# Image-by-image experts: residual stores later in SyncE's order, routing sums earlier, four output buffers, output loads from ScalarE

**Profile.** One profiled execution on the slowest core, in us unless ns is written; L12 is line 12 of the kernel. 1 busy time (PEld: TensorE's weight loads), 2 busy tenths in 40 slices (PEclk: granted clock), 3 DMA queues, 4 the chain that ended last, 5 costly groups with the idle time before them and its releaser, 6 DMA issues.

```text
span 2430.0 us, 56597 instructions
## 1 busy us (share of the span) xinstructions
PE 1971.1 (81%) x20204; PEld 1886.9 (78%) x20204; DVE 1615.8 (66%) x4191; ACT 1260.8 (52%) x2851; POOL 1109.7 (46%) x1463
## 2 busy tenths in 40 slices
PE   5999899898979979999999756767676788888843
PEld 5898798888879979898889656666576688878842
DVE  4576665655667757767777746656566777777765
ACT  4676443333357755666655336665656545454522
POOL 3567112321247651555565414656555755444520
PEclk9999899999979979999999878878787889998965
DMA  4332566776543326877887864555454476666779
GB/s 133 109 102 78 174 196 191 199 211 180 140 127 99 90 84 195 234 227 233 243 259 222 266 221 149 174 164 183 158 175 153 157 252 224 235 228 224 245 263 373
DMA packets 343505, 459.86 MB, mean 189 GB/s; under 512 B 85805, under 2 KB 264493, under 8 KB 341005
## 3 DMA queue, kind: packets, MB, share of 16 engines
q1 hardware_dynamic: 248032, 287.21, 39.3%
q0 software_dynamic: 42128, 100.38, 11.7%
q10 hardware_dynamic: 53073, 68.66, 8.7%
HBM read 291.86 MB, written 174.69 MB: 192 GB/s over the span
## 4 chain that ended last, share of the span: by engine, by line
PE 41%; DVE 16%; DMA 16%; ACT 11%; issue 6%; POOL 4%; SPq 3%; DVEq 2%; ACTq 1%; POOLq 1%
PE ps_y L417 13%; PE ps_a L417 7%; DMA expert_out<-e_out,e_dest 6%; PE ps L417 6%; PE ps_o L1081 5%; PE ps_b L1018 3%; DMA out<-o_out 3%; DMA e_x<-expert_in 3%; DMA patches<-rows_scratch 2%; POOL taps L2084 2%; DVE e_out L1966 2%; ACT e_act L1470 1%; DVE cat_lo L1863 1%; PE ps_tok L912 1%; POOL expert_out L2141 1%
## 5 line engine op out<-in xcount | busy, mean ns | idle before, releaser
L2141 POOL DMA_INDIRECT expert_out<-e_out,e_dest x320 | 339.1, 1060 | 416.4 <-DVE e_out L1966 352.2
L417 PE MATMUL ps_y<-cat_hi,wp 128*128 128x288 f32 x2048 | 483.3, 312 | 1.8 <-DVE cat_lo L1863 1.8
L2120 POOL DMA_DIRECT2D patches<-rows_scratch x348 | 195.3, 604 | 447.2 <-PE ps_o L1068 273.6
L2064 POOL DMA_INDIRECT expert_in<-r_ln,r_pos x288 | 291.0, 1010 | 154.8 <-issue 86.5
L417 PEld LDWEIGHTS ps_y<-cat_hi,wp 128*128 128x128 f32 x2048 | 354.8, 195 | 2.0 <-DVE cat_lo L1863 2.0
L2084 POOL TENSOR_TENSOR taps<-taps,g_rows 96x108 f32<-96x108 f32 (+3 forms) x440 | 252.9, 601 | 159.4 <-ACT g_rows L1320 155.5
L417 PE MATMUL ps_y<-cat_lo,wp 128*128 128x288 f32 x1024 | 308.0, 301 | 0.0
L1405 ACT ACTIVATE bands<-ps_b 112x288 f16<-112x288 f32 (+4 forms) x256 | 105.1, 411 | 357.4 <-PE ps_b L1018 344.4
L417 PE MATMUL ps<-w,h_hi 128*128 x1280 | 278.3, 317 | 14.3 <-DVE h_lo L1957 12.3
L417 PE MATMUL ps<-e_hi,w_now 128*128 128x256 f32 x1280 | 281.0, 303 | 10.9 <-issue 8.3
L1863 DVE SCALAR_TENSOR_TENSOR cat_lo<-ps_o,cat_hi 128x288 fp32r<-128x288 f32 (+1 forms) x576 | 227.6, 419 | 75.5 <-ACT cat_hi L1411 70.3
(11 more groups left out here) (197 smaller groups left out, 4502.2 us busy)
## 6 DMA issues: line engine op xcount, KB each, us to landing
e_x<-expert_in SPq DMA_DIRECT2D x160, 260.0 KB
o_y<-expert_out SPq DMA_DIRECT2D x48, 768.0 KB, 7.1
patches<-rows_scratch SPq DMA_DIRECT2D x160, 192.0 KB
patches<-rows_scratch SPq DMA_DIRECT2D x256, 108.0 KB
patches<-rows_scratch SPq DMA_DIRECT2D x192, 112.0 KB
x_in<-in_x SPq DMA_DIRECT2D x48, 384.0 KB, 3.6
rows_scratch<-rows_st SPq DMA_DIRECT2D x48, 384.0 KB, 4.2
r_x<-in_x ACTq DMA_DIRECT2D x72, 256.0 KB
```

What stands on the lines that cost most here:

```text
L417: mm = eng.matmul(out, lhs[p], rhs[q], start=start and n == 0, stop=stop and n == 2)
L2064: pool.indirect_dma_start(out=xs_dram, out_offset=bass.IndirectOffsetOnAxis(ap=r_pos[:, p % HELD, z, t:t + 1], axis=0), in_=r_ln[:, p % HE ...
L2120: pool.dma_start(patch_target(s, n), patch_source(m, s, n)).then_inc(patch_pooled[s % RING], 16)
L2141: pool.indirect_dma_start(out=ys_dram, out_offset=bass.IndirectOffsetOnAxis(ap=e_dest[:, i, j:j + 1], axis=0), in_=e_out[:, u, j], in_offs ...
```

**Starting point.**

| | before |
|---|---|
| median of three runs | 2439.66 us (2435.57 to 2444.89) |
| profiled execution | 2432.06 us, span 2430.0 us |
| granted TensorE clock, mean | 0.891 |
| PE busy | 1971.1 us (81%) |
| DVE busy | 1615.8 us (66%) |
| ACT busy | 1260.8 us (52%) |
| POOL busy | 1109.7 us (46%) |

**Computes.**

```python
x = x + _L0_conv_ref(_ln_c(x), ...)
t = _to_tokens(x)
t = t + _L0_ffn_ref(_ln_t(t), ...)
x = _from_tokens(t, x)
...
rw, re = jax.lax.top_k(jax.nn.softmax(logits, axis=-1), TOP_K)
rw = rw / jnp.maximum(rw.sum(-1, keepdims=True), 1e-12)
for e in range(E):
    h = jax.nn.gelu(tokens @ w1[e] + b1[e], approximate=False)
    y = h @ w2[e] + b2[e]
    out = out + combine[:, e:e + 1] * y
```

**Modification.**

- SyncE stores a residual four tiles later in its order (`+ 2` becomes `+ 6`).
- In the expert stage the ReLU and the sum of a routed block come at earlier ticks. The convolution stage keeps its ticks.
- `e_out` has four buffers and four semaphores.
- ScalarE issues the loads of the first image's outputs, SyncE those of the second.
- The two weighings of an output group stand in successive tiles; its transposes and store one tile later.
- At the start of the expert stage the biases come with the constants and are picked earlier; GpSimd stores the last six pieces of the convolution's output, where SyncE stored three of them; ScalarE does its first two tiles ahead of the waits for those stores.
- Five residuals instead of six are fetched ahead for the second image.

```diff
-EARLY = 6
+EARLY = 5
+EO = 4
...
-        e_out = sbuf(ctx, "e_out", [128, 2, S // 128, C])
+        e_out = sbuf(ctx, "e_out", [128, EO, S // 128, C])
...
+                turn = lambda first, late: {self.ticks[2 * b + first] + late: b for b in range(BLOCKS) if 2 * b + first >= 0}
+                self.relu, self.add = turn(*relu_from), turn(*add_from)
...
-        plans = (Schedule(conv_ticks), Schedule(expert_ticks))
+        plans = (Schedule(conv_ticks, (-2, 2), (-1, 1)), Schedule(expert_ticks, (-3, 1), (-3, 3)))
...
-            for n in range(18, 21):
-                store_rows_of(n // 6, n % 6)
...
-                while kept < 4 * CPAIRS and plans[1].kept(kept // 2 - CPAIRS, kept % 2) // 4 + 2 <= n:
+                while kept < 4 * CPAIRS and plans[1].kept(kept // 2 - CPAIRS, kept % 2) // 4 + 6 <= n:
                     store_residual(kept)
                     kept += 1
-                if n >= OUT_FIRST and sent < GROUPS_OUT and sent <= (n - OUT_FIRST) // 3 + OB - 2:
-                    load_outputs(sent)
-                    sent += 1
...
-                g = out_group_at(n - 2)
+                g = out_group_at(n - 3)
...
-                k = plan.slot.get(u - 2)
-                if k is not None and k % BT == 0 and k // BT + 1 < BLOCKS:
-                    relu_block(r * BLOCKS + k // BT + 1)
+                b = plan.relu.get(u)
+                if b is not None:
+                    relu_block(r * BLOCKS + b)
...
             input_hi(0)
             input_hi(1)
+            act.wait_ge(gn_dve, 18)
+            act.wait_ge(y_stored, 16 * (24 + 18))
+            act.wait_ge(y_pooled, 16 * 6)
+            for j in range(RY):
+                load_block(BLOCKS + j)
...
+                if n >= OUT_FIRST - 3 and sent < GROUPS_OUT and sent <= (n - OUT_FIRST + 3) // 3 + OB - 2:
+                    load_outputs(sent)
+                    sent += 1
...
-                k = plan.slot.get(u - 1)
-                if k is not None and k % BT == 1 and k // BT + 1 < BLOCKS:
-                    add_block(r * BLOCKS + k // BT + 1)
+                b = plan.add.get(u)
+                if b is not None:
+                    add_block(r * BLOCKS + b)
...
                 if g is not None:
-                    combine(g)
+                    weigh_first(g)
+                g = out_group_at(n - 1)
+                if g is not None:
+                    weigh_second(g)
```

More of the change, by code:

```diff
@@ L210, in build @@
         gap_two0 = sbuf(ctx, "gap_two0", [128, TOP, ITILES])
+        b1 = sbuf(ctx, "b1", [128, CC, E])
         etable0 = sbuf(ctx, "etable0", [1, 2, ETILES], I32)
@@ L221, in __init__ @@
                 self.row = sbuf(on, name + "_row", [128, 4, ETILES])
-                if name == "tables1":
-                    self.ge_b1 = sbuf(on, name + "_ge_b1", [128, ETILES, E])
         with ExitStack() as r1:
@@ L274, in build @@
             tables0 = Tables(r1, "tables0")
+        with ExitStack() as r1:
+            sbuf(r1, "first_held", [128, TP, XC])
+            bias_parts0 = sbuf(r1, "bias_parts0", [128, 2, ETILES, E])
         r_ln = sbuf(ctx, "r_ln", [128, HELD, TP, XC])
@@ L311, in build @@
         tables1 = Tables(ctx, "tables1")
+        bias_parts1 = sbuf(ctx, "bias_parts1", [128, ETILES, E])
         gate = sbuf(ctx, "gate", [128, TOP, TILES])
@@ L317, in build @@
         res_early = sbuf(ctx, "res_early", [128, EARLY, TT, C])
-        sbuf(ctx, "to_wp", [128, 2304], mybir.dt.uint8)
+        sbuf(ctx, "to_wp", [128, 1280], mybir.dt.uint8)
         w2 = sbuf(ctx, "w2", [128, E, 2, CC * C], F32R)
@@ L322, in build @@
         e_dest = sbuf(ctx, "e_dest", [128, ETILES, S // 128], I32)
-        b1 = sbuf(ctx, "b1", [128, CC, E])
         b1_of = sbuf(ctx, "b1_of", [128, 2, CC, ETILES])
@@ L386, in build @@
         y_pooled, filled, tabled, started = sems("y_pooled filled tabled started")
-        w_loaded_1, w_loaded_2, b1_loaded, b2_loaded = sems("w_loaded_1 w_loaded_2 b1_loaded b2_loaded")
+        w_loaded_1, w_loaded_2, b2_loaded = sems("w_loaded_1 w_loaded_2 b2_loaded")
         b1_steps, gate_exp, gate_steps, gate_done = sems("b1_steps gate_exp gate_steps gate_done")
@@ L392, in build @@
         h_hi_done, h_lo_done, e_second, e_out_done = sems("h_hi_done h_lo_done e_second e_out_done")
-        e_scattered = sems("e_scattered0 e_scattered1")
+        e_scattered = sems("e_scattered0 e_scattered1 e_scattered2 e_scattered3")
         o_loaded = sems("o_loaded0 o_loaded1 o_loaded2 o_loaded3")
@@ L418, in three_passes @@
             return mm
-        N_CONST = 10
+        N_CONST = 11
         UNSCALE = 1.0 / (SCALE * SCALE)
@@ L520, in build, with __init__ @@
         class Schedule:
-            def __init__(self, ticks):
+            def __init__(self, ticks, relu_from, add_from):
                 self.ticks = ticks[:SLOTS]
+                turn = lambda first, late: {self.ticks[2 * b + first] + late: b for b in range(BLOCKS) if 2 * b + first >= 0}
+                self.relu, self.add = turn(*relu_from), turn(*add_from)
                 self.slot = {u: k for k, u in enumerate(self.ticks)}
@@ L673, in _ @@
                      (before[:], a["k_before"]), (region[:], a["k_region"]), (token[:], a["k_token"]),
-                     (etiles[:], a["k_etiles"]))
+                     (etiles[:], a["k_etiles"]), (b1[:], a["b1"]))
             leave(sp)
@@ L808, in load_outputs @@
                 n = g % OB
[L809 to L815, removed]
+                if g == GROUPS_OUT:
+                    for u in range(EO):
+                        sp.wait_ge(e_scattered[u], 16 * (S // 128) * STREAM // EO)
+                sp.wait_ge(o_summed, g - OB + 1)
                 sp.dma_start(o_y[:, n].rearrange("p k z c -> p k (z c)"),
@@ L824, in _ @@
                 load_tile(n)
-            for n in range(18, 21):
-                store_rows_of(n // 6, n % 6)
-            kept, sent = 2 * CPAIRS, 0
+            kept = 2 * CPAIRS
             for n in range(EX, STREAM):
                 load_tile(n)
-                while kept < 4 * CPAIRS and plans[1].kept(kept // 2 - CPAIRS, kept % 2) // 4 + 2 <= n:
+                while kept < 4 * CPAIRS and plans[1].kept(kept // 2 - CPAIRS, kept % 2) // 4 + 6 <= n:
                     store_residual(kept)
                     kept += 1
-                if n >= OUT_FIRST and sent < GROUPS_OUT and sent <= (n - OUT_FIRST) // 3 + OB - 2:
-                    load_outputs(sent)
-                    sent += 1
+                if n == STREAM - 2 * EARLY:
+                    for u in range(2):
+                        sp.wait_ge(r_stored[u], 16 * ALL_PAIRS)
                 if n >= STREAM - 2 * EARLY and n % 2 == 0:
@@ L838, in _ @@
                     sp.dma_start(res_early[:, g].rearrange("p k c -> p (k c)"), res_dram[GROUPS_OUT + g]).then_inc(res_loaded, 16)
-            for g in range(sent, 2 * GROUPS_OUT):
+            for g in range(GROUPS_OUT, 2 * GROUPS_OUT):
                 load_outputs(g)
@@ L1449, in _ @@
             act.dma_start(w2[:].rearrange("p e z c -> p (e z c)").bitcast(F32), w_dram[1].rearrange("p e z c -> p (e z c)")).then_inc(w_loaded_2, 16)
-            act.dma_start(b1[:], a["b1"]).then_inc(b1_loaded, 16)
             group_deviation(1)
[L1452 to L1457, removed]
             def input_hi(n):
@@ L1489, in write_out, with load_outputs @@
                 act.dma_start(out_dram[r, :, :, i * TC:(i + 1) * TC], o_out[:, u]).then_inc(o_stored[u], 16)
+            def load_outputs(g):
+                n = g % OB
+                if g == 0:
+                    act.wait_ge(tabled, IMAGES * TABLE_ALL)
+                    for u in range(2):
+                        act.wait_ge(r_stored[u], 16 * ALL_PAIRS)
+                    for u in range(HELD):
+                        act.wait_ge(r_scattered[u], 16 * TP * TOP * (ALL_PAIRS // HELD))
+                    for u in range(EO):
+                        act.wait_ge(e_scattered[u], 16 * (S // 128) * ETILES // EO)
+                after(act, o_summed, g - OB + 1)
+                act.dma_start(o_y[:, n].rearrange("p k z c -> p k (z c)"),
+                              ys_dram[g * 2 * TC:(g + 1) * 2 * TC].rearrange("(k p z) c -> p k (z c)", k=TT, p=128)
+                              ).then_inc(o_loaded[n], 16)
+                act.dma_start(o_acc[:, n].rearrange("p k c -> p (k c)"), res_dram[g]).then_inc(o_loaded[n], 16)
             input_hi(0)
             input_hi(1)
+            act.wait_ge(gn_dve, 18)
[3 more added lines that the diff above has]
+                load_block(BLOCKS + j)
+            act.dma_start(b2[:].rearrange("p e c -> p (e c)"), a["b2"].partition_broadcast(128)).then_inc(b2_loaded, 16)
+            sent = 0
             for n in range(STREAM):
@@ L1499, in _ @@
                 if n == 2:
+                    relu_block(BLOCKS + 1)
                     load_block(BLOCKS + RY)
@@ L1715, in first_biases @@
             def first_biases(r):
-                one, each = tables1.ge, tables1.ge_b1
```

(41 more changed lines are left out.)

**Predicted.** The prediction took TensorE's order of work to bound the kernel after the convolution. Gains of 75 us (two waits), 10 us (output transposes) and 5 us (start), less 5 us cost, made 85 us less: 2,355 us, range 2,315 to 2,405.

**After the run.** Change in run time: -5.0%.

The changed kernel takes 2314.5 us (median of eight runs, 2309.44 to 2322.99) against 2437.24 us for the kernel before in the same comparisons: a ratio of 0.9503, 95% interval 0.948 to 0.9526, so 4.97% or 121 us less. Its profiled execution took 2319.41 us, with a span of 2317.5 us and a mean granted TensorE clock of 0.912. The two profiled executions, from which all that follows is read, differ by 112.5 us in span.

What follows compares the result with a forecast made beforehand.

Steps and rivals of the forecast that it cites:

- two waits of TensorE: Expert tiles mixed with routing: 97.7 us before routing transposes (block sums) and 77.7 us before tile transposes (loads) can go.
- Its size: Tiles mixed with the second image's routing: about 85 us estimated to go from the two TensorE waits, 75 us taken.
- TensorE's busy share of the later windows, 83%: Windows from 1400 to 1900 us: at about 83% busy, TensorE's same 343 us of work need 413 us.
- the next wait: Mixed tiles: ScalarE and VectorE do the same work in less time and become TensorE's next wait, so not all 175 us return.
- The stretch after the routing: Output transposes wait 53.1 us for VectorE's sums; asked for one tile later, with the weighing split, they may lose 10 us.
- the 343 us of the windows from 1400 to 1900 us: TensorE's busy time in these windows, 343 of 500 us, taken as the same after the change.
- The start: Start of the expert stage: ScalarE no longer waits for the convolution's stores before its first tiles, giving some 5 us.
- The price: One early residual less and ScalarE's own issues of loads cost 5 us.

**Why the prediction was right in its sign and its first causes, and 40 us short.**

The forecast was 2,355 us, range 2,315 to 2,405; the kernel takes 2314.5 us, 121 us less than before. That is at the range's lower edge, half a microsecond outside (the measured ratio, put on the 2439.66 us that the forecast started from, gives 2318.4). The main cause is three waits, each costing time by itself: residual stores that held the tile loads behind them in SyncE's order, block sums that VectorE made too late for TensorE, and two output buffers that VectorE had to wait for while the scatters of expert outputs were under way. Undone alone in the changed kernel they cost about 32, 36 and 44 us (2346.33, 2349.02 and 2358.28 us); of the 44, the trace puts 33.3 in the stretch where the buffers are waited for.

**The routing stretch: right in its causes.** This is the stretch of tiles mixed with the second image's routing. The forecast took two waits of TensorE, 97.7 us for the block sums and 77.7 us for tile loads, as the thing to remove. With the sums alone back at their old ticks TensorE waited 111.6 us for block sums again, with the residual stores alone back at their old place 97.4 us for tile loads; with both back the stretch took 508.8 us against 432.2. So they are two costs, and they add. Not all of the second wait was there to win: of the 77.7 us, 47.0 lay in this stretch, where none are left; 16.0 lay before the first tile and 14.7 behind the routing, and these became 15.6 and 23.5.

**Its size: 75 us forecast, 61.3 measured.** The step that failed was taking TensorE's busy share of the later windows, 83%, as what this stretch would reach; it reached 76% (327.63 of 432 us). ScalarE and VectorE carry the routing here, and TensorE now waits 48.9 us for ScalarE's copies and 34.1 us for VectorE's choice of experts. The forecast had said that they would become the next wait, but gave them too little.

**The stretch after the routing: 10 us forecast, 50.1 measured.** This term alone is 40 us too small, the largest miss of the forecast. It put 10 us of TensorE's 53.1 us wait for weighed sums down to weighing an output group in two successive tiles and turning it one tile later. That split gave nothing that shows: with both weighings in one tile again and four buffers the kernel took 2315.54 us, and TensorE waited 2.2 us for the sums ahead of the tail. The sums were late because VectorE stood still ahead of them, 60.8 us in the trace before, until a scatter had left one of the two output buffers: 8.42 us in one turn of a buffer, 5.87 of them landing, so about 4.2 us a tile, an estimate, where the changed kernel needs 3.57. With two buffers in the changed kernel VectorE waited 68.0 us, TensorE 21.8 us for the sums, and the stretch took 390.2 us instead of 356.9. The forecast had the four buffers nowhere in its sum: it read TensorE's waits, and not what held the engine that TensorE waited for. That the result still fell at the edge of the range is the range's width: no term of the sum stood for this loop.

**The clock.** For the same instructions TensorE was busy 345.13 us at a mean granted clock of 0.82 and 327.63 at 0.87 in the routing stretch, 343.12 at 0.92 and 320.22 at 0.96 behind it: 40.4 of the 111.4 us that the two stretches gained. The forecast kept the 343 us of the windows from 1400 to 1900 us fixed. The clock has two levels, 1.2 and 2.4 GHz (0.50 and 1.00 in the rows), and where TensorE paused less, more of the time was at 2.4: from 2100 to 2200 us it was busy for 98.14 us at 1.00, in the tail for 40.22 of 106 us at 0.53. With the stores and the sums both back at their old places the routing stretch went back to 0.80 and 355.61 us busy. No run changes the clock alone. The Trainium skill, "TensorE: Matmul & The Clock Gate", Part 1, says that the throttled state is the default and activity releases it; the trace agrees, as far as these rows go.

**The start: 5 us forecast, none measured.** ScalarE did its first tiles ahead of the waits for the convolution's stores, and TensorE's first product of a tile began at 1413.2 us, 1419.3 before, 6 us earlier. But the first tile's split on VectorE (the low part of the GELU's output, `h_lo`) started at 1428.6 us, 1425.9 before, and TensorE stood 11.2 us in one wait for it, some 7 us of them inside the routing stretch (which is counted from 1421.9 us). In the chain of the changed kernel the last six pieces of the convolution's output, issued by GpSimd, took until 1417.5 us, and the bias table that VectorE needs was loaded behind them:

```profile
1386.84 4.53 POOL y_scratch L2165 x5
1391.37 26.17 DMA y_scratch<-y_acc
...
1419.89 8.67 DMA b<-in_b
1428.58 0.70 DVE h_lo L1982
```

**Who issues the output loads: no part of the gain.** With SyncE issuing the first image's output loads again the kernel took 2307.76 us, ratio 0.9481 (0.9447 to 0.9516) against 0.9503 (0.948 to 0.9526). The Trainium skill, "DMA: Bandwidth & Descriptors", section "Issuing engines are not separate DMA queues", says that DMAs issued by ScalarE, SyncE or GpSimd run on the same 16 DMA engines and that issuing from several saves only the issue time; this run agrees. What counted for SyncE was what it waited for: 348.2 us for residuals.

**The price: 5 us forecast, 1.2 seen.** The forecast took 5 us off for one early residual less and for ScalarE's own issues. The tail took 106.5 us with five early residuals against 105.3 with six. The sixth early residual was not put back alone; with SyncE issuing the loads the kernel was 5 us faster, which is within the intervals.

**What stays open.** With two buffers the later stretch took 390.2 us, before 407.0. The 17 us between may be the old order of weighing and loads, which cost nothing with four buffers and may cost something with two; no run has both. With the stores and the sums both back at their old places the routing stretch took 15.3 us more than before the change; some 7 us of it lie in one wait of TensorE, 10.8 us long, for the first tile's split behind the bias table, and the rest is open. The pair lost 80 us and the buffers 44, together 124 of the 121 gained, within the intervals.

**What to carry to other kernels.**

When an engine waits for another, ask what held that one: TensorE's wait for sums was VectorE's wait for a buffer, and that was a scatter's landing. Count a buffer's round trip (write, issue, landing) against the tiles between two uses; here 8.4 us at 3.6 us a tile needed more than two buffers (four were used; three was not tried). In a queue that issues in order, place a store where its data is ready when its turn comes, behind loads that others wait for.

**What the runs showed of the hardware.**

Transfers took longer to land as the stretch filled up, which no term of the forecast held. In the kernel before, the scatters of expert outputs took 2.6 us at the median in the routing stretch, at a DMA share of 0.49, and 4.4 us behind it, at 0.67. The tile loads of the changed kernel (260 KB each), first from 1450 to 1850 us at a DMA share of 0.59, then from 2100 to 2200 us at 0.90:

```profile
DMA to landing us min/median/max: 2.5/3.2/5.3
```

```profile
DMA to landing us min/median/max: 3.0/5.2/6.1
```

Three tile buffers still carry that, with TensorE 98% busy.
